# The second layer of a small vision tower: expert choice from the un-normalised residual, and a different split of the normalisation

## Chip, cores and metric

The kernel runs as one program on one core of a Trainium2 chip. The metric is the device time of one execution in microseconds (us). A difference of 0.3% (0.7 us) is about what a measurement of this kernel can tell from no change.

## What is computed

Sixteen images of 128x128 are cut into 64 patches each, so there are 1024 tokens of 128 features. The tower has five parts: a gated patch embedding; attention with eight heads; a layer of eight experts of which each token takes two; plain self attention within an image; and a layer in which each of eight experts chooses 16 tokens of each image. `_layernorm` stands ahead of the last four. What the change touches is the last two parts:

```
def _layernorm(x, axis=-1, eps=1e-05):
    return (x - mean(x)) / jnp.sqrt(var(x) + eps)

h = h + _L0_ffn_ref(_layernorm(h), ...)          # eight experts, two per token
n = _layernorm(h)                                 # "second norm" below
h = h + softmax(n @ n.T) @ n                      # within an image
n = _layernorm(h)                                 # "third norm" below
S = softmax(n @ Wg, axis=-1)                      # 8 logits per token
G, I = top_k(S.T, 16)                             # per image, per expert: its 16 tokens
new_x[I] += G * (gelu(n[I] @ W1 + b1) @ W2 + b2)
h = h + new_x
```

## The kernel before

**Tiles.** The 1024 tokens lie in eight tiles `t` of 128 tokens (two images each), tokens on the partitions. A half `c` is four tiles. `h_a` and `h_b` hold the residual, `xn` the normalised tokens, `x4t` a half of `xn` turned (features on the partitions). `bank[0]` to `bank[7]` are the eight banks of PSUM.

**Order.** Every engine has its own stream, written out by hand; semaphores (`S[...]`) are the only link between the streams, so an instruction that waits holds back all that stands behind it on its engine. TensorE is PE, VectorE DVE, ScalarE ACT, GpSimd POOL. There is no planner and no queue choice; SP issues the transfers, none of which is started between the last expert and the output.

**End of the first expert layer.** For an expert `e` and a half `c`, `down(e, c, j)` on PE multiplies four blocks of 128 hidden features (`ft`), each as three matmuls of 512 columns (`three`, L583 to L585), into `bank[6 + c]`. `scale(e, c, j)` on DVE (L1207) adds the bias and the token's weight, giving `scaled[:, c]`; `accumulate` on POOL (L324) adds it to `acc[:, c]`. After the last expert PE turns the sum back to tokens on the partitions, in `bank[4]` and `bank[5]`: half 1 as `acc` of seven experts plus the last `scaled` (L835, L842), half 0 from the finished `acc` (L838).

**Second norm and self attention.** DVE takes mean and variance of each tile (`bn_stats` L1229, `bn_aggr` L1045), POOL makes `rstd` from the variance (`rstd_of`, L278 and L280, a half at a time), DVE writes `xn` (`norm_apply`, L1055), PE turns it (`turn`, L591), ACT copies it to `x4t` (L514), and PE makes the scores (`self_scores`, L854). DVE subtracts the row maximum (`self_front`, L1241 and L1242), ACT takes the exponent (L530), PE turns the probabilities, ACT copies them (L534), PE multiplies (L874), and DVE adds the residual, giving `h_b` (L1259).

**Third norm and choice.** Statistics, `rstd`, `xn`, turning and the copy to `x4t` go the same way. `choose` (L881) multiplies the turned `xn` with `Wg`; DVE subtracts the maximum over the eight logits (L1272, L1273), ACT takes the exponent (L548), DVE normalises, PE turns the result, ACT copies it (L551, tile `st`). DVE then finds the 16 largest per expert and image and writes the one-hot selections (L1288 to L1303), with which PE gathers the tokens from `xn_hi` and `xn_lo`, a split of `xn` (L544 on ACT, L350 on POOL; gather L903). `keep_busy(n, b)` is `n` matmuls of zeros into a free bank (L597).

## Time and profile before

| | us |
|---|---|
| median of three runs | 237.97 (237.75 to 238.45) |
| the profiled execution | 237.1 |
| its span, first to last instruction | 235.2 |

The profile is of one execution of its own. Its span leaves out 1.9 us of the 237.1 us that this execution took. Over the span PE is busy 90% of the time (filler included), DVE 68%, ACT 57% and POOL 34%. Times in the rows are microseconds from the span's start, unless they are marked ns. A row's length can hold the tail of an instruction under which the next one has already begun.

### The profile page before, as it was taken

The page shows a single profiled execution, that of the slowest core. Times are in us where ns is not written, and L with a number is a line of the kernel's source. Part 1 is how long each engine was busy: PE and PEld are TensorE (multiplying, and loading weights), DVE is VectorE, ACT ScalarE, POOL GpSimd, SP SyncE. Part 2 cuts the span into 40 slices and gives each one's busy share as a digit, 9 for nine tenths or more (in the row PEclk, how much of TensorE's full clock was granted, in tenths as well). Part 3 has the DMA queues.
Part 4 walks back from the last instruction along what each step waited for, and adds up shares of the span by engine and source line. Part 5 has one row for each costly group of instructions (what it writes and reads, how often), then busy time and mean ns, then how long its engine had stood idle before and what let it go on. Part 6 is the DMA issues. An engine that isn't in the chain of part 4 may idle for free.

```text
span 235.2 us, 4338 instructions
## 1 busy us (share of the span) xinstructions
PE 212.6 (90%) x1527; PEld 162.0 (69%) x1533; DVE 159.8 (68%) x373; ACT 133.6 (57%) x235; POOL 79.7 (34%) x75
## 2 busy tenths in 40 slices
PE   7599899987648999799999999999999889989993
PEld 2257577856547887588888878887888455469983
DVE  4465573497677669877787878787885677594323
ACT  5273457769444675476767676757584341544520
POOL 0015982024244220016253443526242734460000
PEclk9999999999977999999999999999999999999999
DMA  6999304954456000050605133320200000000002
GB/s 178 333 317 310 142 0 87 198 112 103 93 120 191 3 0 3 14 172 0 179 9 172 61 118 71 108 91 0 89 3 0 3 1 0 0 3 0 0 3 89
DMA packets 28066, 19.84 MB, mean 84 GB/s; under 512 B 23696, under 2 KB 25040, under 8 KB 27920
## 3 DMA queue, kind: packets, MB, share of 16 engines
q1 hardware_dynamic: 28048, 19.61, 29.6%
q8 instruction: 11, 0.18, 0.3%
q14 instruction: 7, 0.06, 0.1%
HBM read 15.90 MB, written 3.70 MB: 83 GB/s over the span
## 4 chain that ended last, share of the span: by engine, by line
PE 62%; DVE 13%; DMA 12%; SPq 3%; POOL 3%; ACT 3%; issue 2%; DVEq 0%; ACTq 0%
PE banks L583 15%; PE banks L585 14%; PE banks L584 14%; DMA rel_dram<-pos_sb 5%; DMA x_in<-x_cols 3%; PE banks L935 3%; DMA rel_sb<-rel_dram 3%; SPq L197 2%; PE banks L607 2%; PE banks L591 2%; POOL rstd L280 2%; PE banks L957 2%; DVE xn L1055 1%; PE banks L747 1%; PE banks L597 1%
## 5 line engine op out<-in xcount | busy, mean ns | idle before, releaser
L476 ACT ACTIVATE banks<-banks,b 128x512 f32<-128x512 f32 x64 | 40.5, 662 | 20.2 <-PE banks L585 17.8
L1152 DVE TENSOR_TENSOR hid_lo<-banks,hid_hi 128x512 fp32r<-128x512 f32 x64 | 40.9, 682 | 0.0
L306 POOL TENSOR_TENSOR w_lo<-raw,w_hi 128x1024 fp32r<-128x1024 f32 x8 | 19.2, 2405 | 42.2 <-ACT w_hi L487 41.6
L1161 DVE CAST hid_hi<-banks 128x512 fp32r<-128x512 f32 x32 | 22.0, 686 | 16.2 <-ACT banks L476 16.2
L583 PE MATMUL banks<-xt_hi,w_hi 128*128 128x512 f32 x64 | 25.9, 404 | 1.0 <-DVE hid_lo L1152 0.9
L324 POOL TENSOR_TENSOR acc<-acc,scaled 128x512 f32<-128x512 f32 x15 | 19.3, 1288 | 18.3 <-DVE scaled L1207 18.2
L597 PE MATMUL banks<-idle 128*128 128x512 bf16 x88 | 23.7, 408 | 1.8 <-DVE idle L992 1.2
L585 PE MATMUL banks<-xt_hi,w_lo 128*128 128x512 f32 x64 | 25.2, 394 | 0.0
L585 PE MATMUL banks<-hid_hi,w_lo 128*128 128x512 f32 x64 | 25.2, 394 | 0.0
L584 PE MATMUL banks<-hid_lo,w_hi 128*128 128x512 f32 x64 | 25.2, 394 | 0.0
L583 PE MATMUL banks<-hid_hi,w_hi 128*128 128x512 f32 x64 | 25.2, 394 | 0.0
L584 PE MATMUL banks<-xt_lo,w_hi 128*128 128x512 f32 x64 | 25.2, 393 | 0.0
L317 POOL TENSOR_TENSOR score<-score,srow 128x512 f32<-128x512 f32 x8 | 11.0, 1376 | 28.9 <-DVE srow L1099 28.9
L481 ACT ACTIVATE hid_hi<-banks 128x512 fp32r<-128x512 f32 x32 | 19.4, 605 | 0.0
L597 PEld LDWEIGHTS banks<-idle 128*128 128x128 bf16 x94 | 9.5, 107 | 10.6 <-issue 2.2
L583 PEld LDWEIGHTS banks<-xt_hi,w_hi 128*128 128x128 f32 x64 | 12.0, 188 | 4.2 <-issue 1.1
L585 PEld LDWEIGHTS banks<-xt_hi,w_lo 128*128 128x128 f32 x64 | 12.0, 188 | 3.0
L584 PEld LDWEIGHTS banks<-hid_lo,w_hi 128*128 128x128 f32 x64 | 12.0, 187 | 3.0
L585 PEld LDWEIGHTS banks<-hid_hi,w_lo 128*128 128x128 f32 x64 | 12.0, 187 | 2.9
L583 PEld LDWEIGHTS banks<-hid_hi,w_hi 128*128 128x128 f32 x64 | 12.0, 187 | 2.9
L584 PEld LDWEIGHTS banks<-xt_lo,w_hi 128*128 128x128 f32 x64 | 12.0, 188 | 2.7
L1081 DVE TENSOR_TENSOR score<-score,rel_sb 128x512 f32<-128x512 f32 x8 | 5.5, 683 | 11.5 <-DMA rel_sb<-rel_dram 11.5
(198 smaller groups left out, 437.0 us busy)
## 6 DMA issues: line engine op xcount, KB each, us to landing
raw<-moe SPq DMA_DIRECT2D x8, 512.0 KB, 5.1
comb_bc<-comb_dram SPq DMA_DIRECT2D x8, 512.0 KB, 4.1
m<-moe SPq DMA_DIRECT2D x1, 2060.0 KB, 8.5
rel_dram<-pos_sb SPq DMA_DIRECT2D x8, 256.0 KB, 3.2
rel_sb<-rel_dram SPq DMA_DIRECT2D x16, 128.0 KB, 3.2
x_in<-x_cols SPq DMA_DIRECT2D x2, 512.0 KB, 6.5
rel_dram<-pads SPq DMA_DIRECT2D x4, 256.0 KB, 7.0
qw<-qkv_w SPq DMA_DIRECT2D x1, 768.0 KB, 9.0
```

The costliest lines, as they stand in the source:

```text
L306: pool.tensor_tensor(w_lo[j][:], raw[j][:], w_hi[j][:].bitcast(F32), ALU.subtract)\
L317: pool.tensor_tensor(a, a, srow[:, 2, t].unsqueeze(2).broadcast_to([P, 8, L]), ALU.mult)\
L324: pool.tensor_tensor(acc[:, c], acc[:, c], scaled[:, c], ALU.add).then_inc(S["acc"], 1)
L476: act.activation(bank[ft][:], bank[ft][:], ACT.Silu, bias=b1[j][:, ft:ft + 1]).then_inc(S["silu"], 1)
L481: act.activation(hid_hi[:, c, ft - 1], bank[ft - 1][:], ACT.Copy).then_inc(S["h_hi_act"], 1)
L583: mm(out_, l_hi, r_hi, start=start, stop=False)
L584: mm(out_, l_hi, r_lo, start=False, stop=False)
L585: return mm(out_, l_lo, r_hi, start=False, stop=stop)
L597: mm(bank[b][:], idle[:, 0:P], idle[:], start=True, stop=True)
L935: last = mm(bank[4 + e % 2][:, 0:NT * SLOT], m1[:, e, F1 + ft * X:F1 + (ft + 1) * X], hmid[:, e % 2, ft], start=ft == 0, stop=ft == 1)
L1152: dve.tensor_tensor(hid_lo[:, c, ft], bank[ft][:], hid_hi[:, c, ft].bitcast(F32), ALU.subtract)\
L1161: dve.tensor_copy(hid_hi[:, c, 2 * pair + 1], bank[2 * pair + 1][:]).then_inc(S["h_hi"], 1)
```

## The change

**Sum in PSUM.** POOL no longer adds the last expert to half 0. `turn_sum(c)` on PE makes both halves from `acc` of seven experts plus the last `scaled`. For half 0 it stands in the middle of `down(7, 1, 1)`, after two of the four blocks; for half 1 behind it. On DVE the statistics of half 0 (`sum_stats(0)`) stand ahead of `scale(7, 1, 1)`.

**Normalisation on ACT.** A new tile `nmr` holds minus mean times `rstd`, written by a small DVE instruction (`norm_shift`). In the second norm ACT writes six tiles of `xn` from its copy `h_a` (0 to 3, 6 and 7), DVE tiles 4 and 5; in the third norm ACT writes all eight from `h_b`. Half 0 goes through turning and scores ahead of half 1.

**Choice.** PE turns `h_b` itself, and `choose` multiplies that with `Wg`. A matmul with a tile of ones gives the column sums of `Wg` (`wsum`). DVE multiplies these by the mean, subtracts the result from the logits, subtracts the maximum over the experts, and multiplies by `rstd` at the end. `xn` of the third norm is then needed for the gather alone. The fillers are set anew: 20 ahead of the turning are gone.

The order of the instructions shows this on PE, where the last half of expert 7 and the sum stand. Before, behind the last matmul of `down(7, 1, 1)`:

```order
L585 MATMUL banks<-hid_hi,w_lo 128x512
L835 MATMUL banks<-cst,acc 128x128 [waits acc]
L835 MATMUL banks<-cst,acc 128x128 x3
L838 MATMUL banks<-cst,acc 128x128 [waits acc]
L838 MATMUL banks<-cst,acc 128x128 x3
L842 MATMUL banks<-cst,scaled 128x128 [waits y_scaled]
L842 MATMUL banks<-cst,scaled 128x128 x3
```

Now, from the end of the second block of `down(7, 1, 1)`; one more block of three follows, and then the same eight matmuls for half 1:

```order
L605 MATMUL banks<-hid_hi,w_lo 128x512
L801 MATMUL banks<-cst,acc 128x128 [waits acc]
L801 MATMUL banks<-cst,acc 128x128 x3
L804 MATMUL banks<-cst,scaled 128x128 [waits y_scaled]
L804 MATMUL banks<-cst,scaled 128x128 x3
L603 MATMUL banks<-hid_hi,w_hi 128x512 [waits h_lo]
L604 MATMUL banks<-hid_lo,w_hi 128x512
L605 MATMUL banks<-hid_hi,w_lo 128x512
```

Half 0 moved ahead of the last two blocks and takes eight matmuls where it took four.

On ACT, the second norm. Before, between the split of the second layer's weights (`u_hi`) and the exponents of self attention:

```order
L510 ACTIVATE u_hi<-m 128x2048 [waits in_moe1]
L519 ACTIVATE h_a<-banks 128x512 [waits ln_stats] x2
L514 ACTIVATE x4t<-banks 128x512 [waits turned] x2
L530 ACTIVATE s_prob<-s_shift 64x4x64 [waits self_shift,zeros_made]
```

Now:

```order
L512 ACTIVATE u_hi<-m 128x2048 [waits in_moe1]
L521 ACTIVATE h_a<-banks 128x512 [waits ln_stats]
L529 ACTIVATE xn<-h_a,nmr,rstd 128x128 [waits ln_shift,ln_rstd,h2_ready]
L529 ACTIVATE xn<-h_a,nmr,rstd 128x128 x3
L521 ACTIVATE h_a<-banks 128x512 [waits ln_stats]
L516 ACTIVATE x4t<-banks 128x512 [waits turned]
L529 ACTIVATE xn<-h_a,nmr,rstd 128x128 [waits ln_shift,ln_rstd,h2_ready]
L529 ACTIVATE xn<-h_a,nmr,rstd 128x128
L516 ACTIVATE x4t<-banks 128x512 [waits turned]
L547 ACTIVATE s_prob<-s_shift 64x4x64 [waits self_shift,zeros_made]
```

Six tiles came in, and each copy now stands behind tiles of the half before it.

On ACT, the choice, from the copies of the turned third norm to the table for the experts. Before:

```order
L514 ACTIVATE x4t<-banks 128x512 [waits turned] x2
L544 ACTIVATE xn_hi<-xn 128x512 [waits ln_out]
L548 ACTIVATE choice<-choice 128x64 [waits choice]
L544 ACTIVATE xn_hi<-xn 128x512 [waits ln_out]
L551 ACTIVATE st<-banks 64x128 [waits choice_turned]
L552 ACT_TABLE_LOAD
```

Now:

```order
L516 ACTIVATE x4t<-banks 128x512 [waits turned] x2
L529 ACTIVATE xn<-h_b,nmr,rstd 128x128 [waits ln_shift,ln_rstd]
L529 ACTIVATE xn<-h_b,nmr,rstd 128x128
L565 ACTIVATE choice<-choice 128x64 [waits choice]
L529 ACTIVATE xn<-h_b,nmr,rstd 128x128 [waits ln_shift,ln_rstd]
L529 ACTIVATE xn<-h_b,nmr,rstd 128x128
L561 ACTIVATE xn_hi<-xn 128x512 [waits ln_out_act]
L569 ACTIVATE st<-banks 64x128 [waits choice_turned]
L529 ACTIVATE xn<-h_b,nmr,rstd 128x128 [waits ln_shift,ln_rstd]
L529 ACTIVATE xn<-h_b,nmr,rstd 128x128 x3
L561 ACTIVATE xn_hi<-xn 128x512 [waits ln_out_act]
L572 ACT_TABLE_LOAD
```

Two tiles stand ahead of the exponent, two tiles and a split between it and the copy `st`, and four tiles and the other split behind `st`.

```diff
@@ -107,6 +107,8 @@
         var_eps = sb(ctx, "var_eps", 4, NT)
         rstd = sb(ctx, "rstd", 4, NT)
         mhalf = sb(ctx, "mhalf", NT)
+        nmr = sb(ctx, "nmr", 2, NT)
+        ones = sb(ctx, "ones", P)
         raw = [sb(ctx, f"raw{j}", RAW0) for j in range(2)]
         b1 = [sb(ctx, f"b1_{j}", FT) for j in range(2)]
         b2s = [sb(ctx, f"b2s{j}", 1) for j in range(2)]
@@ -269,6 +271,7 @@
         @block.gpsimd
         def _(pool):
             pool.memset(mhalf[:], -0.5).then_inc(S["half_made"], 1)
+            pool.memset(ones[:], 1.0).then_inc(S["ones_made"], 1)
             def rstd_of(k, c):
@@ -332,7 +335,6 @@
                         accumulate(2 * i + (1 - j), c)
             for c in range(2):
                 accumulate(6, c)
-            accumulate(7, 0)
             for c in range(2):
                 rstd_of(2, c)
             pool.wait_ge(S["u1_hi"], 1)
@@ -514,12 +516,27 @@
                 act.activation(x4t[:, c * TH:(c + 1) * TH].rearrange("p t j -> p (t j)"), bank[b][:], ACT.Copy)\
                     .then_inc(S["x4t"], 1)
-            for c in range(2):
+            def copy_h2(c):
                 act.wait_ge(S["ln_stats"], 2 * NT + (c + 1) * TH)
                 act.activation(h_a[:, c * TH:(c + 1) * TH].rearrange("p t x -> p (t x)"), bank[4 + c][:], ACT.Copy)\
                     .then_inc(S["h2_ready"], 1)
-            for c in range(2):
-                copy_turned(4 + c, 6 + c, c)
+
+            def norm_apply(k, src, tiles):
+
+                act.wait_ge(S["ln_rstd"], 2 * k + tiles[0] // TH + 1)
+                act.wait_ge(S["ln_shift"], 2 * k - 4 + tiles[0] // TH + 1)
+                for t in tiles:
+                    act.activation(xn[:, t], src[:, t], ACT.Identity, bias=nmr[:, k - 2, t:t + 1], scale=rstd[:, k, t:t + 1])\
+                        .then_inc(S["ln_out_act"], 1)
+
+            copy_h2(0)
+            act.wait_ge(S["h2_ready"], 1)
+            norm_apply(2, h_a, range(0, TH))
+            copy_h2(1)
+            copy_turned(4, 6, 0)
+            act.wait_ge(S["h2_ready"], 2)
+            norm_apply(2, h_a, range(6, NT))
+            copy_turned(5, 7, 1)
             act.wait_ge(S["zeros_made"], 1)
             for c in range(2):
@@ -540,15 +557,18 @@
             def high_tokens(c):
                 tiles = slice(c * TH, (c + 1) * TH)
-                act.wait_ge(S["ln_out"], 3 * NT + (c + 1) * TH)
+                act.wait_ge(S["ln_out_act"], 6 + (c + 1) * TH)
                 act.activation(xn_hi[:, tiles], xn[:, tiles], ACT.Copy).then_inc(S["xn_hi"], 1)
-            high_tokens(0)
+            norm_apply(3, h_b, (0, 1))
             act.wait_ge(S["choice"], 1)
             act.activation(choice[:, 1], choice[:, 0], ACT.Exp).then_inc(S["choice"], 1)
-            high_tokens(1)
+            norm_apply(3, h_b, (2, 3))
+            high_tokens(0)
             act.wait_ge(S["choice_turned"], 1)
             act.activation(st[0:NT * E1, 0], bank[3][0:NT * E1, 0:P], ACT.Copy).then_inc(S["choice_t"], 1)
+            norm_apply(3, h_b, (4, 5, 6, 7))
+            high_tokens(1)
             act.activation(spare[:, 1:2], mhalf[:, 0:1], ACT.Gelu).then_inc(S["table"], 1)
             for g in range(4):
                 act.wait_ge(S["gather_full"], g + 1)
@@ -771,7 +791,20 @@
                     last.then_inc(S["heads_full"], 1)
-            def down(e, c, j, first=False):
+            def tile_of(src, t):
+                return src[:, t // TH, t % TH * P:(t % TH + 1) * P]
+
+            def turn_sum(c):
+
+                pe.wait_ge(S["acc"], 2 + 2 * (E0 - 2) + c + 1)
+                for t in range(TH):
+                    mm(bank[4 + c][:, t * P:(t + 1) * P], tile_of(acc, c * TH + t), ident, start=t == 0, stop=False)
+                pe.wait_ge(S["y_scaled"], 2 + 2 * (E0 - 1) + c + 1)
+                for t in range(TH):
+                    last = mm(bank[4 + c][:, t * P:(t + 1) * P], tile_of(scaled, c * TH + t), ident, start=False, stop=t == TH - 1)
+                last.then_inc(S["acc_turned"], 1)
+
+            def down(e, c, j, first=False, amid=None):
                 if first:
                     pe.wait_ge(S["acc_start"], 2)
@@ -781,6 +814,8 @@
                     w = slice(F0 + ft * X, F0 + (ft + 1) * X)
                     last = three(bank[6 + c][:], w_hi[j][:, w], w_lo[j][:, w], hid_hi[:, c, ft], hid_lo[:, c, ft],
                                  start=ft == 0, stop=ft == FT - 1)
+                    if amid is not None and ft == 1:
+                        amid()
                 last.then_inc(S["y_full"], 1)
             pe.nop().then_inc(S["y_full"], 2)
@@ -823,24 +858,8 @@
                     down(e, 1, j)
             up(7, 1, 1)
             down(7, 0, 1)
-            down(7, 1, 1)
-
-
-
-            def tile_of(src, t):
-                return src[:, t // TH, t % TH * P:(t % TH + 1) * P]
-
-            pe.wait_ge(S["acc"], 2 + 2 * (E0 - 1))
-            for t in range(TH, NT):
-                mm(bank[5][:, t % TH * P:(t % TH + 1) * P], tile_of(acc, t), ident, start=t == TH, stop=False)
-            pe.wait_ge(S["acc"], 2 + 2 * (E0 - 1) + 1)
-            for t in range(TH):
-                last = pe.transpose(bank[4][:, t * P:(t + 1) * P], tile_of(acc, t), ident)
-            last.then_inc(S["acc_turned"], 1)
-            pe.wait_ge(S["y_scaled"], 2 + 2 * E0)
-            for t in range(TH, NT):
-                last = mm(bank[5][:, t % TH * P:(t % TH + 1) * P], tile_of(scaled, t), ident, start=False, stop=t == NT - 1)
-            last.then_inc(S["acc_turned"], 1)
+            down(7, 1, 1, amid=lambda: turn_sum(0))
+            turn_sum(1)
             x4f = x4t[:].rearrange("p t j -> p (t j)")
@@ -854,14 +873,25 @@
                         last = mm(bank[c][b2 * L:(b2 + 1) * L, o:o + L], x4f[:, img], x4f[:, img], start=True, stop=True)
                 last.then_inc(S["self_full"], 1)
-            keep_busy(7, 0)
-            turn(2, 0, 6, xn)
-            keep_busy(2, 0)
-            turn(2, 1, 7, xn)
-            keep_busy(2, 0)
+            def turn_xn(c, b):
+
+                for t in range(c * TH, (c + 1) * TH):
+                    if t in (4, 5):
+                        pe.wait_ge(S["ln_out"], 2 * NT + t - TH + 1)
+                    else:
+                        pe.wait_ge(S["ln_out_act"], t + 1 if t < TH else t - 1)
+                    last = pe.transpose(bank[b][:, t % TH * P:(t % TH + 1) * P], xn[:, t], ident)
+                last.then_inc(S["turned"], 1)
+
+            keep_busy(3, 0)
+            turn_xn(0, 6)
+            keep_busy(2, 3)
             self_scores(0)
+            keep_busy(2, 3)
+            turn_xn(1, 7)
+            keep_busy(2, 3)
             self_scores(1)
-            keep_busy(3, 6)
+            keep_busy(2, 6)
             for c in range(2):
                 pe.wait_ge(S["self_probs"], 2 * c + 2)
                 for t in range(TH):
@@ -875,20 +905,29 @@
                 last.then_inc(S["self_y"], 1)
+            def turn_h3(c):
+
+                for t in range(c * TH, (c + 1) * TH):
+                    pe.wait_ge(S["h3_ready"], t + 1)
+                    last = pe.transpose(bank[c][:, t % TH * P:(t % TH + 1) * P], h_b[:, t], ident)
+                last.then_inc(S["turned"], 1)
+
             def choose(c):
+
                 pe.wait_ge(S["x4t"], 2 + c + 1)
                 for t in range(c * TH, (c + 1) * TH):
                     last = mm(bank[2][:, t * E1:(t + 1) * E1], x4t[:, t], sml[:, WG1:WG1 + E1], start=True, stop=True)
                 return last
-            keep_busy(20, 6)
-            turn(3, 0, 0, xn)
+            pe.wait_ge(S["ones_made"], 1)
+            mm(bank[3][:, 0:E1], ones[:], sml[:, WG1:WG1 + E1], start=True, stop=True).then_inc(S["wsum"], 1)
+            turn_h3(0)
             keep_busy(2, 6)
-            turn(3, 1, 1, xn)
-            keep_busy(1, 6)
             choose(0)
+            turn_h3(1)
+            keep_busy(2, 6)
             choose(1).then_inc(S["choice_full"], 1)
-            keep_busy(6, 6)
+            keep_busy(8, 6)
             pe.wait_ge(S["choice"], 3)
             pe.transpose(bank[3][0:NT * E1, 0:P], choice[:, 2].rearrange("p t e -> p (t e)"), ident)\
                 .then_inc(S["choice_turned"], 1)
@@ -1048,10 +1087,10 @@
                 for t in range(c * TH, (c + 1) * TH):
                     norm_moment(k, t)
-            def norm_apply(k, c, src):
+            def norm_apply(k, c, src, some=slice(0, TH)):
                 dve.wait_ge(S["ln_rstd"], 2 * k + c + 1)
-                for t in range(c * TH, (c + 1) * TH):
+                for t in range(c * TH, (c + 1) * TH)[some]:
                     dve.tensor_scalar(xn[:, t], src(t), mv[:, k, t, 0:1], rstd[:, k, t:t + 1], ALU.subtract, ALU.mult)\
                         .then_inc(S["ln_out"], 1)
@@ -1221,17 +1260,28 @@
             scale(6, 1, 0)
             splits(7, 1)
             scale(7, 0, 1)
-            scale(7, 1, 1)
-
-            for c in range(2):
+
+            def sum_stats(c):
                 dve.wait_ge(S["acc_turned"], c + 1)
                 for t in range(TH):
                     dve.bn_stats(stats[:, 2, c * TH + t], bank[4 + c][:, t * X:(t + 1) * X]).then_inc(S["ln_stats"], 1)
                 norm_moments(2, c)
+
+            def norm_shift(k, c):
+
+                cols = slice(c * TH, (c + 1) * TH)
+                dve.wait_ge(S["ln_rstd"], 2 * k + c + 1)
+                dve.scalar_tensor_tensor(out=nmr[:, k - 2, cols], in0=mv[:, k, cols, 0], scalar=-1.0, in1=rstd[:, k, cols],
+                                         op0=ALU.mult, op1=ALU.mult).then_inc(S["ln_shift"], 1)
+
+            sum_stats(0)
+            scale(7, 1, 1)
             link(dve.memset(st[0:NT * E1, 1], 1.0))
-            for c in range(2):
-                dve.wait_ge(S["h2_ready"], c + 1)
-                norm_apply(2, c, lambda t: bank[4 + t // TH][:, t % TH * X:(t % TH + 1) * X])
+            norm_shift(2, 0)
+            sum_stats(1)
+            norm_shift(2, 1)
+            dve.wait_ge(S["h2_ready"], 2)
+            norm_apply(2, 1, lambda t: bank[5][:, t % TH * X:(t % TH + 1) * X], slice(0, 2))
             def self_front(c):
@@ -1263,14 +1313,21 @@
                     dve.wait_ge(S["h3_ready"], t + 1)
                     norm_stats(3, h_b, t)
                 norm_moments(3, c)
-            for c in range(2):
-                norm_apply(3, c, lambda t: h_b[:, t])
-
-
+
+
+            dve.wait_ge(S["wsum"], 1)
+            dve.wait_ge(S["ln_moments"], 4 * NT)
+            link(dve.tensor_tensor(choice[:, 3], mv[:, 3, :, 0].unsqueeze(2).broadcast_to([P, NT, E1]),
+                                   bank[3][:, 0:E1].unsqueeze(1).broadcast_to([P, NT, E1]), ALU.mult))
+            norm_shift(3, 0)
             dve.wait_ge(S["choice_full"], 1)
             cl = bank[2][:, 0:NT * E1].rearrange("p (t e) -> p t e", t=NT)
-            link(dve.reduce_max(crow[:, 0], cl, AX.X))
-            dve.tensor_tensor(choice[:, 0], cl, bc(crow[:, 0]), ALU.subtract).then_inc(S["choice"], 1)
+            link(dve.tensor_tensor(choice[:, 3], cl, choice[:, 3], ALU.subtract))
+            link(dve.reduce_max(crow[:, 0], choice[:, 3], AX.X))
+            link(dve.tensor_tensor(choice[:, 3], choice[:, 3], bc(crow[:, 0]), ALU.subtract))
+            dve.wait_ge(S["ln_rstd"], 8)
+            dve.tensor_tensor(choice[:, 0], choice[:, 3], bc(rstd[:, 3]), ALU.mult).then_inc(S["choice"], 1)
+            norm_shift(3, 1)
             dve.wait_ge(S["choice"], 2)
             link(dve.reduce_sum(crow[:, 1], choice[:, 1], AX.X))
             link(dve.reciprocal(crow[:, 2], crow[:, 1]))
```

## Rows read from the trace of the kernel before

**Rows 1.** Chain of waits, end of the experts to self attention: start, length, what.
```profile
177.84 0.23 PE banks L583
...
179.25 0.89 PE banks L835 x8
180.14 0.45 PE banks L838 x4
...
180.61 0.89 DVE stats L1229 x4
...
183.36 0.42 DVE xn L1055
...
186.83 0.64 PE banks L854 x16
...
189.79 0.42 ACT s_prob L530
```

**Rows 2.** Timeline of the same stretch: start, length, engine, instructions.
```profile
176.65 0.74 DVE L1207 SCALAR_TENSOR_TENSOR scaled<-banks,b2s,comb_bc 128x512 f32<-128x512 f32 x1
...
179.29 0.75 DVE L1207 SCALAR_TENSOR_TENSOR scaled<-banks,b2s,comb_bc 128x512 f32<-128x512 f32 x1 [1.90 <-PE banks L585]
...
180.41 1.06 PE L842 MATMUL banks<-cst,scaled 128*128 128x128 f32 x8
...
181.70 0.86 DVE L1229 BATCH_NORM_STATS2 stats<-banks 128x6 f32<-128x128 f32 x4
...
183.36 2.66 DVE L1055 TENSOR_SCALAR xn<-banks,mv,rstd 128x128 f32<-128x128 f32 x8 [0.39 <-POOL rstd L280]
...
188.74 0.42 DVE L1242 TENSOR_TENSOR s_shift<-banks,s_row 128x256 f32<-128x256 f32 x1
```

**Rows 3.** Chain of waits, from the third norm to the copied choice.
```profile
195.34 0.78 DVE stats L1041 x4
...
196.79 1.04 POOL rstd L280
...
199.57 1.70 PE banks L881 x16
...
201.55 0.23 DVE choice L1273
...
201.81 0.26 ACT choice L548
...
203.20 0.28 ACT st L551
```

**Rows 4.** Timeline of the third norm and the choice.
```profile
197.85 1.12 DVE L1055 TENSOR_SCALAR xn<-h_b,mv,rstd 128x128 f32<-128x128 f32 x4 [0.46 <-POOL rstd L280]
...
199.39 0.60 ACT L514 ACTIVATE x4t<-banks 128x512 f32<-128x512 f32 x1 [0.98 <-PE banks L591]
...
201.97 0.61 ACT L544 ACTIVATE xn_hi<-xn 128x512 fp32r<-128x512 f32 x1
...
202.66 1.28 POOL L350 TENSOR_TENSOR xn_lo<-xn,xn_hi 128x512 fp32r<-128x512 f32 x1 [0.67 <-ACT xn_hi L544]
...
208.20 0.19 PEld L903 LDWEIGHTS banks<-onehot,xn_hi 128*128 128x128 f32 x1
```

**Rows 5.** Groups of ScalarE's instructions: busy us, mean ns of one, idle before them.
```profile
L389 ACT ACTIVATE q_sb<-banks,sml 128x512 f32<-128x512 f32 x8 | 5.3, 696 | 2.4 <-PE banks L585 2.3
L464 ACT ACTIVATE heads_t<-banks 128x256 f32<-128x256 f32 x16 | 5.2, 382 | 0.1
...
L514 ACT ACTIVATE x4t<-banks 128x512 f32<-128x512 f32 x4 | 2.4, 598 | 9.9 <-PE banks L591 9.9
```

**Rows 6.** TensorE by stretches: length, busy us (instructions), granted clock (share of full), DMA share, GB/s.
```profile
64.00:66.00 2.00, 0.00 (x0) 1.00 0.60 119
67.40:74.00 6.60, 5.09 (x71) 0.50 0.68 191
...
216.00:232.00 16.00, 15.22 (x105) 1.00 0.00 1
```

More of the change, by code:

```diff
@@ L64, in tower @@
              "gated_inner", "mixed", "embed_full", "h_ready",
-             "ln_stats", "ln_moments", "ln_eps", "ln_rstd", "ln_out",
+             "ln_stats", "ln_moments", "ln_eps", "ln_rstd", "ln_shift", "ln_out", "ln_out_act", "ones_made", "wsum",
              "turned", "xt_hi", "xt_lo", "qkv_w_hi", "qkv_w_lo",
```

## The prediction

> **What bounds the kernel now.** I read the chain of waits first, because the change lies in one stretch of it (178 to 206 us of the span), then the timeline of that stretch for what runs beside the chain, then ScalarE's groups for the price of the new instructions, and last TensorE's granted clock. In the stretch no engine is the limit; one short instruction waits for another. The reader should see three things. The sum of half 0 is turned only after the last expert is done, so its statistics begin at 180.61 [rows 1] and those of half 1 at 181.70 [rows 2]. The normalisation then holds the path for both halves: eight DVE tiles in 2.66 us from 183.36 [rows 2]. In the third norm the whole way from statistics over POOL's rstd, the tiles, the turning and the copy to the eight logits stands in the chain, from 195.34 to 201.81, 6.47 us [rows 3], though the logits need only a shift and a scale per token. Behind it the choice and the gather follow without slack, so what is won up to the copy `st` at 203.20 [rows 3] comes off the end, if nothing behind it waits for something else.
>
> **Sum in PSUM.** Half 0's eight matmuls are sixteen passes. Eight such passes take 0.89 us [rows 1], so they take 1.78 us. They begin where the third block began, at 177.84 [rows 1]; their `scaled` was done at 176.65 + 0.74 = 177.39 [rows 2], and the `acc` is older. Half 0 is ready at 179.62, its statistics begin at 179.64, 0.97 us earlier. The price is paid by half 1. PE is saturated here, so the last two blocks end 1.78 us later, at 181.03 instead of 179.25 [rows 1]. `scale` began 0.04 us behind that and took 0.75 [rows 2], so it ends at 181.82. DVE is free for it: the next statistics began 1.09 us after the first four, so half 0's are over at 180.73. PE then adds `scaled` (0.05 to start, 1.06 with its tail [rows 2]), and half 1's statistics begin at 182.97, 1.27 us later than before. POOL's dropped addition was beside the path.
>
> **Second norm.** From first statistics to first tile took 183.36 - 180.61 = 2.75 us [rows 1]. After that comes `norm_shift`, a DVE instruction on four columns; with 0.23 us for the small choice instruction on 64 [rows 3] and 0.03 to start it is 0.26. So ACT may begin half 0 at 182.65, and both engines half 1 at 182.97 + 2.75 + 0.26 = 185.98.
>
> What one ACT tile costs no row shows. Copies of 256 and 512 columns take 382 and 598 ns, so 128 take 274; a bias per partition adds 696 - 598 = 98 ns [rows 5]. The scale per partition has no row; between nothing and the same again I take the same, since it is the same kind of operand: 0.47 us. For the spacing I take 0.42, between full overlap of the second operand (0.37) and none (0.47). The Trainium skill (ScalarE: Activation LUTs, What ACT_TABLE_LOAD costs) gives a fixed price for each such pointer operand and an overlap between neighbours, by which, as an estimate, a tile takes 0.48 us at a spacing of 0.39; the sum would come out within 0.05 us of mine. The bias row agrees with it; no row here has the second operand.
>
> Half 0's four tiles end at 182.65 + 3 x 0.42 + 0.47 = 184.38, and the rest of half 0 stays ahead of half 1. Half 1 is what counts. DVE writes tiles 4 and 5 in 0.33 each (2.66 / 8 [rows 2]), to 186.64; ACT writes 6 and 7 to 185.98 + 0.42 + 0.47 = 186.87. From a last tile to the copy it took 199.39 - (197.85 + 1.12) = 0.42, and the copy 0.60 [rows 4]: 187.89. Scores take 0.05 and 0.64 [rows 1], the shift of a half 0.42 [rows 2] and the row maximum over the same 256 columns as much, so the shift ends at 189.45, against 188.74 + 0.42 = 189.16 now [rows 2]. Now ACT bounds the exponents, the last of which ends at 189.79 + 0.42 = 190.21 [rows 1]. Afterwards the second pair waits for the shift and ends at about 190.4. **This part loses 0.2 us**: the 1.27 us by which half 1 is late are nearly won back by writing four tiles in parallel instead of eight in a row. Bounds: -0.2 (the shift hidden) to +0.9 (ACT tiles without overlap, and half 1's tiles not ready before PE's fillers are through).
>
> **Choice.** The last tile of `h_b` is there at 195.34 [rows 3]. Now: turned and ready to copy 0.42 later, copy 0.60 [rows 4], 0.05 to start, and half of the sixteen logit passes (1.70 for all [rows 3]; 1.0 for eight with the tail, the bound without it being 0.85). PE did the first half while DVE was still at half 1. DVE reads the logits at 197.41 and does four small instructions (subtract, maximum, subtract, scale) where it did two: 4 x 0.26 (201.81 - 201.55 [rows 3]) = 1.04. The exponent begins at 198.45 instead of 201.81: 3.36 us won. Two pieces of cover are needed. The mean times column sums (0.26) and `norm_shift` run behind the statistics, done by 197.0, ahead of the logits. POOL's rstd ends at 196.79 + 1.04 = 197.83 [rows 3] and is wanted by the fourth instruction at 198.19; were the logits quicker, rstd would cap the gain at 3.6.
>
> ACT then stands in the way a little. Exponent to `st` took 203.20 - 201.81 = 1.39 us [rows 3]. Now ACT issues, behind the exponent (0.26 [rows 3]), two tiles (0.42 + 0.47) and the split (0.61 [rows 4]): 1.76 with starts of 0.04, so `st` comes 0.37 late. With ACT tiles between 0.37 and 0.47 apart this is 0.3 to 0.45. **This part wins 3.36 - 0.37 = 3.0 us.**
>
> Queued behind `st` are four tiles (1.73), a split and the table for the experts. The second split ends 0.28 + 1.73 + 0.61 and starts of 0.08, 2.7 us, behind the start of `st`; POOL's half of it takes 1.28 [rows 4] and is done 4.0 behind. The gather of tile 4, which needs it, began at 208.20 [rows 4], 5.0 behind `st`. That is hidden with 1.0 us left.
>
> **Sum.** 3.0 - 0.2 = 2.8 us. The profiled execution took 237.1 us: span 235.2 and 1.9 around it. It would take 234.3. The median shown is 0.87 us above it, so I forecast **235.2 us**. Its own range: a gain of 1.9 (second norm at +0.9, choice at 2.8) to 3.7 (-0.2 and 3.5), that is 234.3 to 236.1.
>
> **Rivals.**
> - *Half 1 is not won back.* It is 1.27 us late at the statistics, and ACT's copies stand behind tiles. If PE's turning, fillers and scores line up worse than I assume, 0.9 is lost instead of 0.2, and 0.3 more where ACT's tiles delay `st`: about 236.2. For it: each copy now has other work ahead of it. Against: the DVE tiles alone end 0.2 us ahead of the ACT ones.
> - *The clock falls; not faster or slower.* TensorE stood still from 64 to 66, and from 67.4 to 74.0 its clock was granted at 0.50, the lower level of 1.2 GHz; in the last stage it is busy 15.22 of 16 us at full clock [rows 6]. The change takes 20 fillers out ahead of the turning of the third norm and leaves waits for copies. A fall of the same 6.6 us in a stage that PE bounds would cost 3.3 us, and the time would be 238.5; it decides from 5.6 us on, where half the length eats the 2.8. Against: the longest wait that I find for PE is some 1.3 us, at the exponents of half 1, shorter than the one at 64. The Trainium skill (TensorE: Matmul & The Clock Gate, HAM oscillation) tells of kernels whose clock drops in waits between bursts of matmuls; by that rule the removed fillers speak against the change.
> - *ACT bounds the gather.* If its tiles cost twice what I take, the second split, then POOL's half, then the expert table end some 2 us later and eat the 1.0 us of room, and `st` is 1 us late: about 236.5.
> - *More is won.* If the second norm gains because the first half is through early and DVE never waits, and `st` isn't delayed: 234.0.
>
> **Chances.** My case 0.72, half 1 not won back 0.10, the clock 0.06, ACT at the gather 0.04, more won 0.08. Faster by over 0.3% holds for all but the clock and the tails: 0.92; within 0.3%: 0.03; slower: 0.05. For 8 in 10 the range takes in my case and most of the first and last rival: 234.0 to 236.4.
>
> **What would show it.** Right: first statistics of half 0 about 1 us earlier, of half 1 about 1.3 later; last exponent of self attention within 0.5 us of 190.2; logits read about 2.1 us behind the last tile of `h_b`; `st` 0.3 to 0.4 us behind the turned choice; from `st` to the end no change. Wrong: a granted clock under 1.0 behind 185; a gather that waits for `xn_lo`; ACT tiles of over 0.6 us; half 1's exponents ending 0.7 us or more late.

## The result, and the profile after

| | before | after |
|---|---|---|
| median, us (20 runs each, taken in turn on one chip) | 238.26 (236.77 to 240.39) | 237.36 (234.77 to 240.93) |
| ratio of the times | | 0.9927, 95% interval 0.9899 to 0.9955 |
| profiled execution, us | 237.1 | 237.78 |
| its span, us | 235.2 | 236.0 |
| from the scaling of half 0 of expert 7 to the end of the span, us | 58.55 | 56.84 |

The medians are over all runs, the ratio leaves disturbed ones out. By the ratio the change wins 0.7%, 1.7 us, by the medians 0.9 us; forecast were 2.8 us, and 237.36 lies outside the range of 234.0 to 236.4.

The profiled execution of after is longer than that of before, and yet its median is lower. Both hold because the two executions differ ahead of the changed stretch, where the instructions are the same but for one fill on POOL at the start. The last row of the table leaves that part out. It begins where DVE starts to scale half 0 of the last expert: 176.65 of 235.2 before [rows 2], 179.16 of 236.0 after. I call this stretch the tail. It is 1.71 us shorter, which agrees with the ratio. Over all executions on record the whole kernel wins a little less: 1.1 us on the mean (237.4 over 40 of after, 238.6 over 117 of before), give or take some 0.6. I put the 2.5 us ahead of the tail down to the clock: before it fell once [rows 6], in the execution after three times, and 2.4 of the 2.5 us had come up behind the second of its falls (DVE's first addition to `h_b` begins at 62.4 there, and at 60.0 before). The columns are the window, its length, busy time of PE, its weight loads, DVE, ACT and POOL, the granted clock, DMA share and GB/s:

```profile
8.00:10.00 2.00, 2.00 (x3) 0.88 (x4) 1.08 (x4) 0.00 (x0) 0.00 (x0) 0.61 1.06 295
56.00:58.00 2.00, 2.00 (x28) 1.67 (x32) 0.94 (x3) 1.22 (x3) 1.44 (x1) 0.56 1.01 204
76.00:78.00 2.00, 1.21 (x6) 1.21 (x7) 1.35 (x5) 1.10 (x4) 1.92 (x3) 0.50 0.00 0
190.00:200.00 10.00, 8.59 (x70) 6.11 (x69) 7.35 (x32) 4.62 (x10) 4.03 (x5) 1.00 0.00 1
200.00:216.00 16.00, 13.90 (x88) 9.95 (x88) 11.17 (x38) 10.71 (x24) 7.87 (x8) 1.00 0.00 1
216.00:232.00 16.00, 15.60 (x109) 14.01 (x108) 6.15 (x12) 6.07 (x14) 0.00 (x0) 1.00 0.00 1
```

The last three rows lie in the tail, where the clock is at 1.00 throughout.

The chain of waits of after (start, length, what). To set it against before, take off 2.51 us (the third block of `down(7, 1, 1)` began at 177.84 there [rows 1], and the turning that now stands in its place begins at 180.35 here):

```profile
180.35 0.89 PE banks L801 x8
181.24 0.89 PE banks L804 x8
...
184.43 1.13 PE banks L804 x8
...
185.58 0.89 DVE stats L1267 x4
...
187.15 1.04 POOL rstd L283
...
188.21 0.04 DVE nmr L1274
188.25 1.02 issue
189.27 0.41 DVE xn L1094
...
193.50 0.42 ACT s_prob L547
...
199.13 0.50 PE banks L912 x4
199.66 0.60 ACT x4t L516
200.31 1.07 PE banks L919 x8
201.40 0.24 DVE choice L1325
...
202.43 0.02 ACT choice L565
...
202.59 0.87 ACT xn L529 x2
203.49 0.37 ACT xn_hi L561
...
204.02 0.26 ACT st L569
```

New in it is the pair at 188.21: the small instruction that writes `nmr` starts and then 1.02 us pass in which the engine waits for nothing that the profile shows. The timeline of after says what lies beside it (start, length, engine, line, operation, output and inputs, and in brackets the idle time before and what ended it):

```profile
179.16 0.74 DVE L1246 SCALAR_TENSOR_TENSOR scaled<-banks,b2s,comb_bc 128x512 f32<-128x512 f32 x1
182.17 0.89 DVE L1267 BATCH_NORM_STATS2 stats<-banks 128x6 f32<-128x128 f32 x4 [2.27 <-PE banks L804]
184.89 0.16 DVE L1274 SCALAR_TENSOR_TENSOR nmr<-mv,rstd 128x4 f32<-128x4 f32 x1 [0.43 <-POOL rstd L283]
...
188.15 2.31 POOL L345 TENSOR_TENSOR u_lo<-m,u_hi 128x512 fp32r<-128x512 f32 x2
188.21 1.13 DVE L1274 SCALAR_TENSOR_TENSOR nmr<-mv,rstd 128x4 f32<-128x4 f32 x1 [1.46 <-POOL rstd L283]
...
189.46 0.88 ACT L529 ACTIVATE xn<-h_a,nmr,rstd 128x128 f32<-128x128 f32 x2 [1.63 <-DVE nmr L1274]
...
197.97 1.09 DVE L1309 SCALAR_TENSOR_TENSOR h_b<-banks,s_row,h_a 128x128 f32<-128x128 f32 x4
```

The same instruction takes 0.16 us for half 0 and 1.13 us for half 1. POOL has made the `rstd` for which it waits, and goes straight on to the low parts of the second layer's weights, `u_lo`, 0.06 us before DVE starts. The first of those two subtractions ends at 188.15 + 2.31 / 2 = 189.31, the small instruction at 188.21 + 1.13 = 189.34. The tiles of both engines then wait for it: DVE's next in line, ACT's by the semaphore.

**Where the 1.71 us come from.** From the start of the tail to the end of the last exponent of self attention it takes 193.92 - 179.16 = 14.76 us, against 190.21 - 176.65 = 13.56 before [rows 1, 2]: 1.20 lost. From the last tile of `h_b` to the exponent of the choice it takes 202.43 - 199.06 = 3.37 instead of 6.47 [rows 3]: 3.10 won. From there to `st` it takes 1.59 instead of 1.39 [rows 3]: 0.20 lost. That makes 1.70; from `st` to the end of the span it is 31.98 against 32.00.

### The profile page after: what moved, and what is told of

The parts are those of the page before. It is cut to its first block, busy times and chain, and to the rows that moved or that the text cites. A ratio compares the mean times of both kernels' runs of the same rounds, so it can differ in the third digit from the quotient of the medians.

```text
span 236.0 us, 4346 instructions
## 1 busy us (share of the span) xinstructions
PE 212.3 (90%) x1527; PEld 163.2 (69%) x1527; DVE 158.1 (67%) x366; ACT 139.2 (59%) x249; POOL 78.1 (33%) x75
## 4 chain that ended last, share of the span: by engine, by line
PE 65%; DVE 11%; DMA 11%; ACT 4%; SPq 3%; issue 2%; POOL 2%; DVEq 0%
PE banks L603 15%; PE banks L605 14%; PE banks L604 14%; DMA rel_dram<-pos_sb 6%; PE banks L627 4%; DMA rel_sb<-rel_dram 3%; PE banks L974 3%; DMA x_in<-x_cols 3%; SPq L199 2%; PE banks L767 2%; PE banks L996 2%; DVE xn L1094 1%; DVE onehot L1360 1%; DVE xg_lo L1367 1%; PE banks L919 1%
## 5 line engine op out<-in xcount | busy, mean ns | idle before, releaser
L327 POOL TENSOR_TENSOR acc<-acc,scaled 128x512 f32<-128x512 f32 x14 | 18.1, 1296 | 15.7 <-DVE scaled L1246 15.2
L617 PE MATMUL banks<-idle 128*128 128x512 bf16 x74 | 20.5, 410 | 1.2 <-DVE idle L1031 1.2
L755 PE MATMUL banks<-cst,score 128*128 128x128 f32 x32 | 6.0, 316 | 8.0 <-POOL score L320 8.0
L617 PEld LDWEIGHTS banks<-idle 128*128 128x128 bf16 x74 | 7.5, 108 | 8.1 <-issue 2.2
```

Of the source, the lines that this page charges most:

```text
L327: pool.tensor_tensor(acc[:, c], acc[:, c], scaled[:, c], ALU.add).then_inc(S["acc"], 1)
L617: mm(bank[b][:], idle[:, 0:P], idle[:], start=True, stop=True)
```

## Experiments

Theory H: the hold. The `nmr` instruction, with two inputs in SBUF, can't run beside POOL's subtraction, and its 0.97 us (1.13 - 0.16) is what the second norm lost beyond the forecast. Its rivals are that the loss lies in ACT's tiles and copies (the prediction's rival), or in the waits that the new order of PE brought. For each kernel the tail is measured as above.

| kernel | scaling starts | span | tail | `nmr` of half 1 | ratio to before, 95% |
|---|---|---|---|---|---|
| before | 176.65 | 235.2 | 58.55 | | |
| after | 179.16 | 236.0 | 56.84 | 1.13 | 0.9927 (0.9899 to 0.9955) |
| POOL waits | 177.76 | 233.6 | 55.84 | 0.16 | 0.9922 (0.9883 to 0.9961) |
| one input | 177.96 | 234.2 | 56.24 | 0.58 (four) | 0.9886 (0.9842 to 0.9929) |
| choice alone | 176.01 | 232.5 | 56.49 | | 0.9916 (0.9887 to 0.9945) |
| sum and norm alone | 178.00 | 237.8 | 59.80 | 1.13 | 1.0031 (0.9988 to 1.0075) |
| double hold | 178.84 | 237.4 | 58.56 | 2.12 | 0.9946 (0.9902 to 0.9990) |
| choice alone, again | 176.23 | 231.8 | 55.57 | | (4 runs) |
| choice alone, more filler | 178.18 | 233.8 | 55.62 | | 0.9872 (0.9830 to 0.9914) |
| after, again | 181.00 | 237.8 | 56.80 | 1.14 | 0.9972 (0.9921 to 1.0023) |
| the same, split behind `st` | 179.78 | 235.5 | 55.72 | | 0.9979 (0.9939 to 1.0020) |
| before, again | 177.07 | 235.6 | 58.53 | | 1.0077 (1.0031 to 1.0124) |
| after, a third time | 180.77 | 237.6 | 56.83 | 1.14 | 0.9875 (0.9782 to 0.9969) |

The tails of the repeated kernels agree within 0.04 us (58.55 and 58.53; 56.84, 56.80 and 56.83), though the span is given to 0.1 only; the ratios don't. Before against itself came out 0.8% slower, with an interval that leaves 1 out, and two kernels with tails of 55.62 and 55.72 have ratios of 0.9872 and 0.9979. So a ratio here is good to about 1%, its interval notwithstanding, and not to the 0.3% that I took at the start; the tail tells the kernels apart.

**1. POOL waits for the small instruction.**

```diff
             pool.wait_ge(S["u1_hi"], 1)
+            pool.wait_ge(S["ln_shift"], 2)
```

> GpSimd waits for the shift of half 1 of the second norm before it begins to split the second layer's weights; nothing else is changed from the changed kernel. The tail is counted from the start of VectorE's scale of half 0 of the last expert to the end of the span: 58.55 us before the change, 56.84 after it. Theory (GpSimd's first subtraction holds the small VectorE instruction that multiplies mean and rstd): that instruction falls from 1.13 us to 0.16, the tiles of half 1 begin 1.0 us earlier, tail 55.8; the time is about 1.0 us below the changed kernel's. Rival (the instruction waits for rstd's landing or for ScalarE's copy of half 1, whatever GpSimd does): still 1.1 us, tail 56.8. Second rival (the later weight split holds up something else): the instruction is short, but the tail stays over 56.5.

The timeline of this kernel, DVE and POOL:

```profile
186.81 0.16 DVE L1275 SCALAR_TENSOR_TENSOR nmr<-mv,rstd 128x4 f32<-128x4 f32 x1 [1.46 <-POOL rstd L283]
...
187.11 2.32 POOL L346 TENSOR_TENSOR u_lo<-m,u_hi 128x512 fp32r<-128x512 f32 x2 [0.34 <-DVE nmr L1275]
```

POOL starts 0.3 us behind DVE instead of ahead of it, the instruction takes 0.16, and the tail is 55.84, 1.00 shorter, as theory H expected. The last exponent of self attention ends at 191.13 + 0.42 = 191.55 in this kernel's chain, 13.79 behind the start of the tail: 0.23 more than before, and the forecast was 0.2. Apart from the hold, the second norm is what the prediction made of it.

**2. The same value with one tensor input.**

```diff
-                dve.scalar_tensor_tensor(out=nmr[:, k - 2, cols], in0=mv[:, k, cols, 0], scalar=-1.0, in1=rstd[:, k, cols],
-                                         op0=ALU.mult, op1=ALU.mult).then_inc(S["ln_shift"], 1)
+                for t in range(c * TH, (c + 1) * TH):
+                    last = dve.tensor_scalar(nmr[:, k - 2, t:t + 1], mv[:, k, t, 0:1], rstd[:, k, t:t + 1], -1.0, ALU.mult, ALU.mult)
+                last.then_inc(S["ln_shift"], 1)
```

> The shift is made by four VectorE instructions of one column, each with one tensor input and the other factor as a scalar per partition, in place of one instruction with two tensor inputs; GpSimd's stream is that of the changed kernel. Theory in its narrow form (only VectorE instructions with two tensor inputs from SBUF are held while GpSimd works): none of the four takes over 0.2 us, together 0.3 to 0.6, tail 56.1 to 56.3. In its wide form (any small VectorE instruction on SBUF is held there): the first takes 1.0 us or more, tail 56.9 to 57.3. Rival (a wait for rstd or the copy): as the wide form.

The timeline, POOL and DVE:

```profile
186.95 2.31 POOL L345 TENSOR_TENSOR u_lo<-m,u_hi 128x512 fp32r<-128x512 f32 x2
187.01 0.58 DVE L1275 TENSOR_SCALAR nmr<-mv,rstd 128x1 f32<-128x1 f32 x4 [1.46 <-POOL rstd L283]
```

POOL again starts 0.06 us ahead of DVE, and four instructions run beside it in 0.58 us. So POOL being busy doesn't hold every DVE instruction. The edit changes two things at once, though, the second tensor input and the width of four columns. An instruction further on in the same kernel speaks for the input: a reciprocal with one input of four columns takes 0.18 us by itself and 0.18 beside the next two of POOL's subtractions.

```profile
191.90 0.18 DVE L1300 RECIPROCAL s_row<-s_row 128x4 f32<-128x4 f32 x1
192.23 2.32 POOL L345 TENSOR_TENSOR u_lo<-m,u_hi 128x512 fp32r<-128x512 f32 x2 [2.97 <-ACT s_prob L547]
192.91 0.18 DVE L1300 RECIPROCAL s_row<-s_row 128x4 f32<-128x4 f32 x1
```

The tail is 56.24: 0.6 of the 1.0 us come back, the other 0.4 are the three instructions more.

**3. The choice alone.** The sum, the second norm and the copies as before.

```diff
-            down(7, 1, 1, amid=lambda: turn_sum(0))
-            turn_sum(1)
+            down(7, 1, 1)
...
-            sum_stats(0)
             scale(7, 1, 1)
+            for c in range(2):
+                sum_stats(c)
...
-            norm_shift(2, 0)
-            sum_stats(1)
-            norm_shift(2, 1)
```

> Only the choice and the third norm are changed (logits from the turned residual, scaled at the end; ScalarE normalises the eight tiles of the third norm); the sum of the experts and the second norm stay as before. If the parts add up, this part is worth 2.8 us in the tail: 55.7 to 55.8, and the time 2.5 to 3.0 us below before. If half of it depended on the halves being out of step: tail 56.5 or more.

The tail is 56.49, not 55.7. Its clock windows of one microsecond show why; the columns are as in the first fence:

```profile
196.00:197.00 1.00, 1.00 (x8) 1.00 (x9) 0.23 (x2) 0.64 (x2) 0.92 (x2) 0.80 0.00 0
197.00:198.00 1.00, 0.77 (x4) 0.45 (x5) 0.67 (x3) 0.23 (x1) 0.17 (x1) 0.50 0.00 0
...
199.00:200.00 1.00, 1.00 (x3) 0.30 (x2) 0.26 (x2) 0.95 (x2) 0.00 (x0) 0.50 0.00 0
200.00:201.00 1.00, 1.00 (x7) 0.51 (x6) 0.16 (x2) 0.46 (x2) 0.94 (x1) 1.00 0.00 0
```

From within the first of these windows up to 200 the clock was granted at 0.50, its lower level of 1.2 GHz. That is the stretch of the choice. In the chain of this kernel the fillers then stand ahead of the turning of the choice:

```profile
195.93 1.30 PE banks L918 x8
...
197.46 2.94 PE banks L614 x7
200.40 0.12 PE banks L931
```

The seven fillers of the chain took 2.94 us, 0.42 each, and the choice's turning waited behind them; in experiment 6 below ten of them took 2.32, 0.23 each. A filler that is to keep the clock up stands on the path when the clock is down.

**4. The sum and the second norm alone.** The choice as before.

```diff
-            turn_h3(0)
+            keep_busy(20, 6)
+            turn(3, 0, 0, xn)
...
-            norm_shift(3, 0)
+            for c in range(2):
+                norm_apply(3, c, lambda t: h_b[:, t])
```

> Only the sum in PSUM and the second norm are changed; the choice and the third norm stay as before. If the parts add up, this part costs 1.1 us: tail 59.6 to 59.7, of which 1.0 is the held VectorE instruction; the time 0.8 to 1.3 us above before. By the recorded forecast it would cost 0.2: tail 58.75. Rival (the sum and second norm win, and the choice lost more than its trace shows): tail under 58.5.

The view of the tile `nmr` (minimum, median and maximum in ns, first and last start):

```profile
L1263 DVE SCALAR_TENSOR_TENSOR nmr<-mv,rstd x2: 163/648/1133, 183.7 to 187.1; 128x4 f32<-128x4 f32 x2
```

The hold is there without the new choice, and the tail is 59.80: this half of the change loses 1.25 us by itself. With experiment 6 below (55.57, a win of 2.98) the two halves add up to 1.73; after wins 1.71.

**5. The hold doubled.** POOL's first two subtractions as one of 1024 columns.

```diff
-            for n in range(4):
-                pair = slice(2 * n, 2 * n + 2)
-                if n == 2:
+            for n, pair in enumerate((slice(0, 4), slice(4, 6), slice(6, 8))):
+                if n == 1:
```

> From the changed kernel, with GpSimd's first two weight subtractions of 512 columns issued as one of 1024 columns, so that the first one lasts twice as long; VectorE's stream is unchanged. Theory (the instruction with two inputs from SBUF is held until GpSimd's running instruction ends): the shift of half 1 takes 2.2 to 2.4 us in place of 1.13, and the tail, counted from the start of VectorE's scale of half 0 of the last expert to the end of the span, is 57.9 to 58.1 us (56.84 in the changed kernel). Rival (a fixed cost of changing over, whatever GpSimd's length): 1.1 us still, tail 56.8.

The timeline, POOL and DVE:

```profile
187.83 2.16 POOL L344 TENSOR_TENSOR u_lo<-m,u_hi 128x1024 fp32r<-128x1024 f32 x1
187.89 2.12 DVE L1273 SCALAR_TENSOR_TENSOR nmr<-mv,rstd 128x4 f32<-128x4 f32 x1 [1.46 <-POOL rstd L283]
```

The small instruction now takes 2.12 us and ends when POOL's does (190.01 and 189.99). So POOL's instruction sets its length: with POOL's doubled from 1.16 to 2.16 us, DVE's goes from 1.13 to 2.12 (a little under the 2.2 expected), at four columns both times. The tail is 58.56, 0.5 more than expected at the upper end. Its clock windows hold the rest:

```profile
189.00:190.00 1.00, 0.00 (x0) 0.00 (x0) 1.00 (x2) 0.00 (x0) 0.99 (x1) 1.00 0.00 0
190.00:191.00 1.00, 0.61 (x3) 0.44 (x3) 0.98 (x4) 0.87 (x2) 0.00 (x0) 0.73 0.00 0
191.00:192.00 1.00, 1.00 (x5) 0.44 (x3) 0.42 (x1) 0.35 (x2) 0.00 (x0) 0.50 0.00 0
...
193.00:194.00 1.00, 1.00 (x12) 0.61 (x11) 0.42 (x1) 0.00 (x0) 0.00 (x0) 0.56 0.00 0
```

PE stood still for the whole of 189 to 190. Behind that the clock fell to 0.50, and it was back at 1.00 by 194. The tail is 1.72 us longer than that of after: 2.12 - 1.13 = 0.99 are the hold, and I put the other 0.73 down to the fall. They lie where the clock is down: from the end of the small instruction to the end of the last exponent it takes 195.34 - 190.01 = 5.33 us, against 193.92 - 189.34 = 4.58 in after.

**6. The choice alone, again**, the kernel of experiment 3.

> The kernel with the choice alone changed, once more. Its tail was 56.49 us with the granted clock at 0.50 from about 196.8 to 200.0, ahead of the turned choice. Theory (this fall cost 0.9 us, and the part is worth 2.9 without it): if the clock holds through the tail the tail is 55.5 to 55.7; if it falls again in the same place it is 56.3 to 56.6. Rival (the choice is worth 2.1 whatever the clock does): 56.4 to 56.6 at full clock too.

```profile
197.00:198.00 1.00, 1.00 (x7) 0.52 (x8) 0.67 (x3) 0.46 (x2) 0.40 (x1) 1.00 0.00 0
199.00:200.00 1.00, 0.67 (x4) 0.42 (x5) 0.24 (x2) 0.97 (x3) 0.00 (x0) 1.00 0.00 0
```

These are the same windows of the same program, at 1.00, and the tail is 55.57. So the fall of experiment 3 is the execution's and not the program's, and it cost 0.92 us. This execution was on another chip than experiment 3; experiments 1 and 2, with the same choice and on the chip of experiment 3, had no fall in the tail either.

**7. The choice alone with more filler** in the waits of the third norm and of self attention.

```diff
             self_scores(1)
-            keep_busy(3, 6)
+            keep_busy(6, 6)
...
             turn_h3(0)
-            keep_busy(2, 6)
+            keep_busy(3, 6)
             choose(0)
             turn_h3(1)
-            keep_busy(2, 6)
+            keep_busy(3, 6)
```

> The kernel with the choice alone changed, with five more fillers on TensorE: three ahead of the turned exponents of self attention, one behind each half's turning of the residual, all in places where TensorE waits for a copy. Theory (the waits between short bursts let the clock fall): granted clock 1.00 from the last expert to the end, tail 55.5 to 55.7. Rival (the fall has nothing to do with the waits): the clock falls as often as without them. Second rival (the fillers come into the path): clock 1.00 and a tail over 55.9.

No fall in the tail, and 55.62 us. Whether the filler prevented one can't be told from a single execution, as experiment 6 had none either. What it shows is that this filler is free at full clock (0.05 us). With 235.67 us against 238.37 it had the lowest ratio of all, 0.9872.

**8. The changed kernel again**, on the chip of experiments 5 to 7.

> The changed kernel once more, on the same chip as the others of this call. If its first profile is typical: tail 56.7 to 57.0, shift of half 1 held for 1.0 to 1.2 us, and the time 1.3 to 2.0 us below before. If the early part of its first profile (2.5 us longer up to the last expert, with an extra fall of the clock near 9 us) belongs to the kernel and not to the run: the start of the scale of half 0 is again over 178.5 us, against 176.65 before.

Tail 56.80, hold 1.14. The time missed: 0.6 us below before by the medians (237.79 and 238.37), not 1.3 to 2.0. The scaling began at 181.00, over 178.5 for the second time, which left open whether the change makes the part ahead of it longer. The last two runs were for that.

**9. The split behind `st`**, on top of experiment 7. This takes ACT's first split out of the way of the copy of the turned choice.

```diff
             norm_apply(3, h_b, (2, 3))
-            high_tokens(0)
             act.wait_ge(S["choice_turned"], 1)
...
+            high_tokens(0)
             norm_apply(3, h_b, (4, 5, 6, 7))
```

> The choice alone with the longer filler runs, and the split of the first four tiles behind the copy of the turned choice on ScalarE. If the two tiles and the split are what makes that copy late (1.60 us behind the exponent's start, against 1.39 before the change), it comes 0.2 us earlier, and from the start of the last expert's scaling of half 0 to the end of the span it takes 55.4 us instead of 55.6. Rival: the low parts of the split are then late for the gather of tile 4, or hold VectorE's small instructions, and nothing is won or 0.3 us lost (55.6 to 55.9). By the first theory the second low part is done some 0.5 us before the gather of tile 4 wants it.

The chain has `st` at 203.23, 1.39 behind the exponent at 201.84: the 0.2 us come back. But the tail is 55.72, no shorter. The timeline of the search for the 16 largest, POOL and DVE, and below it the same instruction in experiment 7:

```profile
204.10 1.27 POOL L353 TENSOR_TENSOR xn_lo<-xn,xn_hi 128x512 fp32r<-128x512 f32 x1 [3.14 <-ACT xn_hi L558]
204.94 0.51 DVE L1350 TENSOR_SCALAR st<-st 64x128 f32<-64x128 f32 x1
```

```profile
202.00 1.27 POOL L353 TENSOR_TENSOR xn_lo<-xn,xn_hi 128x512 fp32r<-128x512 f32 x1 [2.64 <-ACT xn_hi L558]
203.51 0.22 DVE L1350 TENSOR_SCALAR st<-st 64x128 f32<-64x128 f32 x1
```

The later split makes POOL's low part later, to 205.37, and now a comparison on DVE runs into it: 0.51 us instead of 0.22, done at 205.45. So the rival came true: 0.2 won and 0.3 lost to a held instruction. This one has a single tensor input and constants, so two tensor inputs are not the only form that is held.

**10. Before again, and 11. after a third time**, beside experiment 9.

> The kernel before under another name, so the ratio has to hold 1.000. If the length of the part ahead of the change is set by chance (how often the clock falls in it) and not by the change, the last expert's scaling of half 0 starts anywhere between 176 and 181 us, as in the other profiles, and from there it takes 58.5 us to the end of the span. Rival: the kernel before always stays below 177.

> The changed kernel a third time. From the scaling of half 0 to the end 56.8 us, the hold of the second norm's small instruction 1.0 us. If the part ahead of the change is left to chance, the scaling starts between 176 and 181 us and the ratio is 0.993 within its interval; rival: the change makes the part ahead longer, the scaling starts over 178.5 for the third time, and the ratio stays near 0.997.

The tails repeat (58.53 and 56.83). The scaling starts at 177.07 in before, which isn't under 177 but is close to it, and at 180.77 in after, over 178.5 for the third time. The ratio of 0.9875 doesn't stand against that: it is made of three of the eight runs, at 234.4 to 235.4, and the median of all eight is 238.91 us, against 238.78 of before.

What settles more is that the span of every execution is on record, and not only of the profiled ones. Less the kernel's tail, taken as the same in each, it gives the part ahead: 175.9 to 181.6 us over the 40 executions of after, 178.5 on the mean, and 175.1 to 181.2 over 97 of before, 178.1 on the mean. The difference of 0.4 is smaller than its uncertainty, some 0.6. The granted clock over the span is alike too, 0.977 on the mean over the 40 and 0.978 over the 97. Experiments 1 and 2 start at 177.8 and 178.0 with the same instructions ahead of the scaling as after; experiments 7 and 9, without the new sum, at 178.2 and 179.8. I take the starts for chance; an effect of some tenths of a us isn't excluded, and that stays open.

## Why the prediction was wrong

**The step that failed** is the price of `norm_shift` in the second norm: "a DVE instruction on four columns; with 0.23 us for the small choice instruction on 64 and 0.03 to start it is 0.26". For half 0 that is so, 0.16 us. For half 1, the one that counts, it took 1.13, because POOL starts on `u_lo` as soon as `rstd` is written, which is the moment at which the instruction may start as well. Experiments 1, 2 and 5 show it: back at 0.16 us without the overlap, no hold in the form with one tensor input, and nearly twice as long with twice the work on POOL. So the last exponent ended 1.2 us late in after, which is the prediction's own sign of being wrong ("0.7 us or more late"). I had priced the instruction by its size, and did not look at what POOL does at that moment. The row that the price was taken from even had POOL beside it, at its `xn_lo` to 201.99, and wasn't held; but that instruction reads one of its two inputs from PSUM (`banks`), and `norm_shift` reads both from SBUF:

```profile
200.72 1.27 POOL L350 TENSOR_TENSOR xn_lo<-xn,xn_hi 128x512 fp32r<-128x512 f32 x1 [2.90 <-ACT xn_hi L544]
201.55 0.22 DVE L1273 TENSOR_TENSOR choice<-banks,crow 128x64 f32<-128x64 f32 x1
```

The Trainium skill (SBUF — State Buffer, Who interferes with whom) states the rule: a VectorE instruction with two SBUF inputs contends with a GpSimd instruction that reads SBUF, and the one that issues first keeps the shared ports to its end. The traces of after and of experiment 5 agree, where the two instructions end 0.03 and 0.02 us apart. The same section counts `tensor_scalar` among the operations that can contend; the 0.51 us of experiment 9 agree with that, while the four narrow ones of experiment 2, 0.58 us together, ran free.

**The sum in PSUM** came as worked out: the first statistics of half 0 0.95 us earlier (forecast 0.97), of half 1 1.37 later (1.27; the terms named there add up to 182.93 and not to 182.97, so to 1.23).

**The second norm without the hold** too: ACT's tile takes 0.477 to 0.494 us (0.47), four in 1.65 and so 0.39 apart (0.42). From the statistics of half 1 to the end of the last exponent experiment 1 takes 191.55 - 184.18 = 7.37 us; the forecast was 190.4 - 182.97 = 7.43.

**The choice**: 3.10 us won at the exponent, forecast 3.36. The second half's copy comes 0.60 behind the last tile of `h_b` and not 0.42, because `choose(0)` stands ahead of it and PE begins this turning only at 199.13; eight logit passes took 1.09 to the read instead of 1.0. `st` was 0.20 late, forecast 0.37, since the tiles stand 0.39 apart and the copy starts before the split has ended. So the part is 2.90 instead of 3.0. From `st` to the end nothing changed, as forecast.

**The rivals.** "Half 1 is not won back" named the size (0.9 and 0.3 us, 236.2) but the wrong place: not ACT's copies or PE's fillers, which experiment 1 shows to be on time. "The clock falls" did not happen in the tails of the three profiles of after; experiments 3 and 5 show that it can, at 0.92 and 0.73 us, less than the 3.3 that I priced. "ACT bounds the gather" did not happen; experiment 9 shows the low part colliding with DVE first.

**The rest of the miss.** The tail gives 237.97 - 1.71 = 236.3, still in the range. The median of 237.36 is 1.1 us above that: 0.3 of it is the median of before in the same comparison, 238.26, and the other 0.8 are what the two medians differ by less than the two tails (0.9 against 1.71). The tails repeat, so this lies ahead of them, in a part that by experiments 10 and 11 spreads over some 6 us in either kernel. Whether it is chance alone stays open. The range had no term for it, though the clock's rows of the part ahead were shown.

## What to carry to other kernels

An instruction on four columns is not cheap by being small: ask what POOL runs at the moment at which it may start, above all where both wait for the same semaphore or one wrote what the other waits for. Where they meet, let POOL wait (0.3 us of its idle time bought 1.0 us here) or give the value through a scalar operand (0.6 us here, as it took four instructions). And measure a change of 1% from a fixed instruction near it to the end of the span, since the part ahead can vary by more than the change is worth.

Of the versions measured, the choice without the new sum and norm was best: a tail of 55.57 to 55.62 us against 56.84 after and 58.55 before. The new sum and norm lose 0.2 to 0.3 us even without the hold (55.84 with the choice).

## What the runs showed of the hardware

- A DVE instruction with two inputs in SBUF that takes 0.16 us by itself took 1.13 and 2.12 us, to within 0.03 us of the end of POOL's subtraction of 512 and of 1024 columns that had started 0.06 us earlier.
- Not held beside POOL: four instructions on one column with a per-partition scalar in place of the second tensor, 0.58 us together; a reciprocal of four columns, 0.18; a subtraction with one of its two inputs in PSUM, 0.22. A comparison of 128 columns with a constant, in SBUF, was held once, 0.51 us instead of 0.22.
- The clock of one and the same program fell in one execution and not in another (experiments 3 and 6). In experiment 5 PE stood still for 1.6 us, from 188.78 to 190.39; within 190 to 191 the clock fell from 1.00 to 0.50, and within 193 to 194 it came back.
